# Key and value maps of a neighbourhood attention without border: 54x54 made 48x48, key ranges clamped, no zero fill, late query taps in turn

## The chip, the cores and the metric

The kernel runs as one program on all 8 cores of one Trainium2 chip. The metric is the device time of the slowest core in microseconds. The kernel before was timed three times: 1340.87, 1349.35 and 1351.06 us, median 1349.35. One more execution was profiled; it took 1346.31 us, and its slowest core (core 2) spans 1344.5 us from its first to its last instruction. All rows shown here are of that core.

Each core does the first three layers whole, on the same data as the others. In the fourth layer a core does 12 of the 96 rows of the image. So the first 437 us, of which this document speaks, are the same work on every core.

## The reference, cut to what matters

The image has 128 channels and 96x96 pixels. Layer 0 is an attention over a dilated neighbourhood:

```python
qkv = depthwise_conv3x3(group_norm(x)) + qkv_b         # q, k, v: 8 heads of 16 channels
# KS = 8, STRIDE = 2, DIL = 2
ic = min(i // s * s + (s - 1) // 2, L - 1)             # 2 neighbouring queries share a window
r = ic % d;  ii = ic // d;  Lsub = L // d              # keys lie on the even pixels: 48 x 48
start = min(max(ii - (k - 1) // 2, 0), Lsub - k)       # the window is clamped into the axis
...
logits = q * scale . k[window]                         # 8 x 8 keys for each query
attn = softmax(logits);  out = attn . v[window]
x = x + proj(out)
```

With stride 2 the centre query of each pair is the even one, so keys and values are needed at even rows and columns alone: a map of 48x48 positions. Layers 1 to 3 (message passing over rows, a 3x3 convolution, a deformable convolution) aren't touched by the change.

## The kernel before, in words

**Tiles.** The attention goes over 72 tiles of 8x16 queries, 12 blocks of rows (`tr`) by 6 tiles (`tc`). One tile is 128 queries: two halves of 8x8, each with its own 11x11 range of keys (`KR = KC = 11`), which covers the 8x8 windows of all its queries. Keys of the range that a query doesn't see are masked: the queries and keys carry 22 extra rows in which a sum of large negative numbers falls on them. `window(t)` gives where in the key map the range of half `t` begins.

**The key and value maps.** Both maps are 54x54 (`KP`): the 48x48 positions with a border of 3 all around, so that a range can begin outside of the axis. The keys (`Kst` in SBUF, bf16, in three parts whose sum is the fp32 value, stacked over partitions) need zeros in the border, and so do the values (`values` in DRAM, 54x54 rows of 136 fp32, 544 B each). GpSimd (POOL) writes the zeros: two memsets of the staging buffers `Ksp` (L547), two of the border rows of `Kst` (L561, L562), and one DMA of 2916 rows over all of `values` (L568). Between the DMA of the key masks (L563) and that DMA stands a `g.drain()`.

**Keys.** TensorE makes the key map in six parts of 8 rows (`kv` 0 to 5, L1113), then the value map (6 to 11). For each key part ScalarE (ACT) copies it out (L903, L904), POOL subtracts (L576, `k_rest`), ACT rounds (L887, `kr`), POOL subtracts again (L581, `k_split`), and the DMA queue of SP sends the three parts to DRAM (L451, `k_out`) and from there, stacked, into `Kst` (L461, `k_in`). Two staging buffers go round, so part 2 waits until part 0 has landed (`k_out0`). The order on ACT is written by hand (`L0_ORDER`): kv 0, kv 1, kr 0, load of query band 2, kv 2, kr 1, kv 3, kr 2, band 2, kv 4, kr 3, `root`, kv 5, ... `root` (L882) is a square root that VectorE (DVE) waits for before it scales weights (L1496) and goes on with query band 2.

**Queries.** They are six bands of 16 rows. DVE does the 8 further taps of the 3x3 filter for bands 0 to 3 (L1474). Bands 4 and 5 are POOL's, in the attention: 32 "late taps", one of which is a product (L615) and a sum (L620) over 8 rows, with a `g.drain()` before each. Of these, 4 come before the first tile, then 4 in each block of tiles from block 0 to block 6.

**Per block.** ACT rounds the queries of block tr+2 at tiles 1 and 3 of block tr (L851), each followed by a subtraction on POOL (L597, `query_rest`), and the second round waits for the first subtraction. SP sends them out (L466) and back stacked (L477). POOL also loads the query masks of the next block (L601) at tile 0. In a slot of the loop the engines work on neighbouring tiles: in slot n ACT copies the transposed weights of tile n (L919), takes the exponentials of tile n+1 (L912), and TensorE transposes tile n (L1161), makes scores of tile n+2 (L1149), weighs the values of tile n (L1174).

The functions of POOL, as they stand in the loop:

```python
def prepare(n):
    tr, tc = divmod(n, TC)
    if tc == 0 and 1 <= tr < TR - 1:
        g.wait_ge(S["s_ready"], TC * tr)
        load_masks(tr + 1)
    if tc in (2, 4) and tr < TR - 2:
        query_rest(tr + 2, (tc - 2) // 2)
```

Of the kernel before, what the change touches and what calls it, by code (L numbers as in the profile page):

```python
# [37 lines left out]
SUB = 48  # L38
# [14 lines left out]
PADK = 3  # L53
KP = PADK + SUB + 3
# [3 lines left out]
def window(t):  # L58

    return min(4 * t, PADK + SUB - KS)  # L60

# [24 lines left out]
def attention_masks():  # L86
# [8 lines left out]
    for t in range(TR):  # L95
        for a in range(8):
            start = min(max(4 * t + a // 2 - 3, 0), SUB - KS)
            for r in range(window(t), window(t) + KR):
                if not start <= r - PADK < start + KS:
                    qmask[r % KR, t, :, a, :] = FAR  # L100
                    qmask[KR + r % KC, :, t, :, a] = FAR
# [28 lines left out]
def build_program(nc, d, consts, first, qmask, kmask, xq, kparts, qparts, values, out):  # L130

    with ExitStack() as ctx:
# [99 lines left out]
        zeros = Sxf[0][0:KP, 0:ROWV]  # L232
# [3 lines left out]
        kpart = [[Ksp[i][:, j, :, PADK:PADK + SUB] for j in range(3)] for i in range(2)]  # L236
# [70 lines left out]
        names = """x_in0 x_in1 x_in2 x_in3 w_in c_in cst_in f_in v_zeros v_ones v_zero vt_in0 vt_in1 vt_in2 vt_in3  # L307
# [3 lines left out]
        kst_pads km_in k_rest k_round k_split k_out0 k_out1 k_in ksp_pads q_round q_split q_out q_in0 q_in1 qm_in0 qm_in1  # L311
# [87 lines left out]
        FIRST_TAPS = 4  # L399
# [14 lines left out]
        def _(sp):  # L414
# [33 lines left out]
            for i in range(6 + 1):  # L448
# [4 lines left out]
                if i == 1:  # L453
                    sp.wait_ge(S["kst_pads"], 1)
                if i >= 1:
# [3 lines left out]
                    for slot, part in enumerate(K_PARTS):  # L459
                        at = (PADK + 8 * k) * KP  # L460
# [23 lines left out]
            def values_in(n):  # L484
# [5 lines left out]
                if tc == 0:  # L490

                    last = min((r + KR - 1 - PADK) // 8, 5)
# [49 lines left out]
        def _(g):  # L542

            nc.gpsimd.memset(zeros, 0.0).then_inc(S["v_zeros"], 1)

            for k in Ksp:
                i = nc.gpsimd.memset(k, 0.0)  # L547
            i.then_inc(S["ksp_pads"], 1)

# [9 lines left out]
            g.drain()  # L559
            g.wait_ge(S["kvw_ready"], 2)  # L560
            nc.gpsimd.memset(Kst[0:STACK, :, 0:PADK * KP], 0.0)  # L561
            nc.gpsimd.memset(Kst[0:STACK, :, (PADK + SUB) * KP:], 0.0).then_inc(S["kst_pads"], 1)  # L562
# [3 lines left out]
            g.drain()  # L566
            g.wait_ge(S["v_zeros"], 1)
            g.dma_start(values, zeros.unsqueeze(1).broadcast_to([KP, KP, ROWV])).then_inc(S["v_zero"], 16)  # L568
# [55 lines left out]
            def prepare(n):  # L624
# [7 lines left out]
                k = FIRST_TAPS + len(TAP_TILES) * tr + TAP_TILES.index(tc) if tc in TAP_TILES else len(LATE_TAPS)  # L632
                if k < len(LATE_TAPS):
                    late_tap(k)
            for k in range(FIRST_TAPS):
                late_tap(k)
# [152 lines left out]
        def _(act):  # L789
# [65 lines left out]
            def values_out(i):  # L855
# [10 lines left out]
                act.wait_ge(S["v_zero"], 16)  # L866
                at = PADK + 8 * i
                for a in range(2):
                    act.dma_start(values[at + a:at + 8:2, PADK:PADK + SUB].rearrange("j b c -> b j c"),
# [3 lines left out]
            for what, n in L0_ORDER:  # L873
# [19 lines left out]
                else:  # L893
                    act.wait_ge(S["kv_ps"], n + 1)
                    src = ps[:, 4 + n % 4, 0:384].rearrange("p (a b) -> p a b", b=SUB)
                    if n < 6:
                        if n == 0:
# [937 lines left out]
```

## Time and profile before

| what | us |
|---|---|
| runs shown, median | 1349.35 (1340.87 to 1351.06) |
| profiled execution | 1346.31 |
| its slowest core, span | 1344.5 |
| spans of the eight cores | 1326.0 to 1344.5 |
| first stage: norm, maps, queries | 0 to 140 |
| attention, 72 tiles | 140 to 437 |
| layers 1 to 3 | 437 to 1344.5 |

A row of a timeline gives the start, the duration, the engine, the line, what is written and read, how many instructions are merged, and in square brackets how long the engine was idle before it and what ended that. SPq and ACTq are DMA issues on the queues of SyncE and ScalarE; their duration is that of the issue, not of the transfer.

### The profile page before, as it was taken

To read this page: it belongs to the slowest core of one execution; us is meant where nothing else is said; L and a number is where in the kernel's file an instruction comes from. 1 tells how busy PE (TensorE), PEld (TensorE's weight loads), DVE (VectorE), ACT (ScalarE), POOL (GpSimd) and SP (SyncE) were. 2 spreads that over 40 slices of the span, in tenths; PEclk is the share of its full clock that TensorE was granted. 3 is DMA by queue.
4 is the path that set the end of the run, shared out by engine and by line. 5 is a ranking of instruction groups with operands and counts; after the bars stand their busy time and mean duration, and the time that the engine had idled before them with its cause. 6 is when DMAs were issued, how large, how long until landed. Compare 5 with 4: busy or idle time off the path is not lost.

```text
span 1344.5 us, 34124 instructions; the slowest of 8 cores (1326.0 to 1344.5 us)
## 1 busy us (share of the span) xinstructions
PE 1163.1 (87%) x14848; PEld 993.5 (74%) x14848; DVE 842.8 (63%) x1364; ACT 437.0 (33%) x839; POOL 526.7 (39%) x455
## 2 busy tenths in 40 slices
PE   0978988898998799999999999679794999999997
PEld 0534677787787688888888888345484999999996
DVE  7847677788787211111333333974648999999996
ACT  1234565566565400000200000100014655555542
POOL 2333857765110240000100000774326877777752
PEclk9979888899899899999999999879996999999998
DMA  8679766879681400000000000000000000000000
GB/s 246 138 140 197 165 116 113 141 145 152 126 137 43 174 2 2 2 3 2 2 3 2 3 3 2 1 0 0 0 0 1 1 1 1 7 1 1 7 1 7
DMA packets 69375, 70.29 MB, mean 52 GB/s; under 512 B 21280, under 2 KB 64752, under 8 KB 68585
## 3 DMA queue, kind: packets, MB, share of 16 engines
q1 hardware_dynamic: 53369, 57.49, 20.3%
q0 software_dynamic: 4208, 5.87, 3.0%
q10 hardware_dynamic: 11648, 4.74, 1.6%
q8 instruction: 117, 1.92, 0.6%
q14 instruction: 33, 0.27, 0.1%
HBM read 59.85 MB, written 12.50 MB: 54 GB/s over the span
## 4 chain that ended last, share of the span: by engine, by line
PE 67%; DVE 9%; DMA 8%; issue 7%; POOL 4%; SPq 2%; POOLq 1%; ACT 1%; DVEq 1%; ACTq 1%
PE ps L1236 24%; PE ps L1354 14%; PE ps L1272 6%; PE ps L1339 6%; PE ps L1174 4%; PE ps L1161 4%; DVE pad L1573 4%; DMA pad<-values 3%; POOL work L677 2%; PE ps L1149 2%; PE ps L1305 2%; DMA kparts<-work 2%; PE ps L1203 2%; DMA vec<-in_L_conv_qkv_b 2%; DVE XG L1474 1%
## 5 line engine op out<-in xcount | busy, mean ns | idle before, releaser
L1236 PE MATMUL ps<-pad,w1T 128*64 128x96 f32 x6840 | 326.2, 249 | 34.0 <-DVE pad L1573 34.0
L1236 PEld LDWEIGHTS ps<-pad,w1T 128*64 128x64 f32 x6840 | 290.4, 136 | 68.9 <-DVE pad L1573 67.1
L1354 PE MATMUL ps<-Fwin,pad 128*128 128x176 f32 x1296 | 220.4, 316 | 10.5 <-issue 5.7
L1573 DVE SCALAR_TENSOR_TENSOR pad<-ps,pad 128x96 f32<-128x96 f32 x190 | 49.0, 258 | 283.6 <-PE ps L1236 283.6
L1354 PEld LDWEIGHTS ps<-Fwin,pad 128*128 128x128 f32 x1296 | 196.4, 192 | 12.4 <-issue 7.1
L761 POOL TENSOR_TENSOR pad<-pad 128x768 f32<-128x768 f32 x108 | 160.9, 1490 | 84.6 <-PE ps L1339 65.0
L677 POOL TENSOR_TENSOR work<-pad 128x392 f32<-128x392 f32 (+1 forms) x52 | 72.3, 1423 | 195.2 <-DVE pad L1439 195.2
L1030 ACT ACTIVATE pad<-ps 128x384 f32<-128x384 f32 x216 | 94.4, 488 | 93.2 <-PE ps L1339 92.9
L1509 DVE TENSOR_REDUCE pad<-ps 128x8 f32<-128x968 f32 x72 | 84.0, 1166 | 45.8 <-PE ps L1149 45.4
L1339 PE MATMUL ps<-cst,pad 128*128 128x128 f32 x693 | 98.0, 277 | 12.0 <-POOL pad L761 7.4
L793 ACT ACTIVATE tiny<-tiny 128x1 f32<-128x1 f32 x4 | 0.8, 202 | 319.7 <-DVE tiny L1430 319.7
L919 ACT ACTIVATE pad<-ps 121x512 f32<-121x512 f32 x144 | 79.2, 594 | 65.9 <-PE ps L1161 65.3
L1174 PE MATMUL ps<-pad 121*64 121x17 f32 x2304 | 85.0, 216 | 12.6 <-issue 5.4
L1339 PEld LDWEIGHTS ps<-cst,pad 128*128 128x128 f32 x693 | 84.8, 143 | 14.3 <-POOL pad L761 8.1
L1174 PEld LDWEIGHTS ps<-pad 121*64 121x64 f32 x2304 | 77.9, 144 | 22.4 <-issue 11.7
L1517 DVE TENSOR_TENSOR work<-ps,pad 128x968 f32<-128x968 f32 x72 | 84.0, 1167 | 11.1 <-DMA values<-work 5.4
L1161 PE MATMUL ps<-cst,work 128*121 128x128 f32 x576 | 87.7, 300 | 1.0 <-issue 1.0
L1161 PEld LDWEIGHTS ps<-cst,work 128*121 128x121 f32 x576 | 77.2, 204 | 3.1 <-issue 1.5
L1773 DVE TENSOR_TENSOR wcmT<-ps,wcmT 128x1056 f32<-128x1056 f32 x54 | 67.7, 1254 | 9.2 <-PE ps L1354 8.3
L912 ACT ACTIVATE work<-work 128x968 f32<-128x968 f32 x72 | 72.3, 1003 | 0.8 <-DVE work L1517 0.8
L1773 DVE TENSOR_TENSOR w2T<-ps,wcmT 128x1056 f32<-128x1056 f32 x54 | 67.9, 1258 | 4.5 <-PE ps L1354 1.7
L1149 PE MATMUL ps<-work,pad 118*64 118x121 bf16 x1152 | 54.1, 241 | 18.4 <-DMA pad<-qparts 10.5
(234 smaller groups left out, 1745.6 us busy)
## 6 DMA issues: line engine op xcount, KB each, us to landing
pad<-qparts SPq DMA_DIRECT2D x72, 192.0 KB, 7.1
pad<-values SPq DMA_DIRECT2D x144, 64.3 KB
qparts<-work SPq DMA_DIRECT2D x12, 576.0 KB, 4.0
XG<-in_x SPq DMA_DIRECT2D x4, 1152.0 KB, 13.3
XG<-in_x SPq DMA_DIRECT2D x12, 384.0 KB, 10.3
work<-in_L_conv_feat_s SPq DMA_DIRECT2D x1, 4096.0 KB
work<-kparts SPq DMA_DIRECT2D x36, 108.0 KB, 5.0
pad<-in_qmask POOLq DMA_DIRECT2D x12, 264.0 KB, 6.1
```

The source lines that it names most:

```text
L677: nc.gpsimd.tensor_tensor(dsts[k], d[a], d[b], op).then_inc(ready, 1)
L761: nc.gpsimd.tensor_tensor(PR[c % 2].rearrange("p (s a b) -> p s a b", a=WA, b=WB), HU[par][:, sl, :].unsqueeze(3).broadcast_to([C, CH, WA, ...
L1030: nc.scalar.activation(dst, src, ACT.Copy).then_inc(S["t_ev"], 1)
L1161: i = nc.tensor.transpose(ps[0:KEYS, 4 + j, 128 * q:128 * q + 128], Sx[n % 2][:, 4 * j + q], ident)
L1174: i = mm(ps[64 * e:64 * e + 64, 6 + n % 2, 256 + VW * h:256 + VW * h + VW], PT[0:KEYS, 128 * h + 64 * e:128 * h + 64 * e + 64], VT[n % VBU ...
L1236: m = mm(ps[o, bank, 0:W], w1T[:, t, o], rows[:, src, t:t + W], start=False, stop=(t == 8))
L1339: i = nc.tensor.transpose(ps[0:rows_out, 6 + k % 2, 128 * j:128 * j + 128], s, ident)
L1354: i = mm(ps[:, 3 * (c % 2) + j // 2, 256 * (j % 2):256 * (j % 2) + WINS * CPG], PTS[(2 * c + j // 3) % 4][0:WK, 128 * (j % 3):128 * (j % 3 ...
L1509: V.tensor_reduce(smax[par], sc, AX.X, ALU.max)
L1517: V.tensor_tensor(Sx[par], sc, smax[par].unsqueeze(2).broadcast_to([C, HEADS, KEYS]), ALU.subtract).then_inc(S["s_sub"], 1)
L1573: V.scalar_tensor_tensor(out=rw, in0=ps[:, bank, 0:W].unsqueeze(1), scalar=0.0, in1=rw, op0=ALU.max, op1=ALU.add).then_inc(S["row_new"], 1)
L1773: V.tensor_tensor(GM[c % 2].rearrange("p (s c w) -> p s c w", s=CH, w=WINS), ps[:, 3 * (c % 2):3 * (c % 2) + 3, :].rearrange("p b (s n) -> ...
```

## The change: what it does

The maps are 48x48. `window` begins a range at `4 * t - 3`, clamped at 0 below and at 37 above, so no range leaves the map and no zeros are needed. The memsets, the fill of `values` and the waits on them go, and the two drains around the key mask's DMA with them. Of the masks the comparison with the window drops the 3. Parts of keys are 8x48 = 384 elements instead of 432, contiguous in the staging buffer. The four late taps ahead of the tiles go, and the 32 taps are dealt out from block 0 to block 7, in the same places of a block.

```diff
-PADK = 3
-KP = PADK + SUB + 3
+KP = SUB
 ...
 def window(t):
-    return min(4 * t, PADK + SUB - KS)
+    return min(max(4 * t - 3, 0), SUB - KR)
...
-        kpart = [[Ksp[i][:, j, :, PADK:PADK + SUB] for j in range(3)] for i in range(2)]
+        kpart = [[Ksp[i][:, j] for j in range(3)] for i in range(2)]
...
-        FIRST_TAPS = 4
...
                 if i == 1:
-                    sp.wait_ge(S["kst_pads"], 1)
+                    sp.wait_ge(S["kvw_ready"], 2)
...
-                        at = (PADK + 8 * k) * KP
+                        at = 8 * k * KP
...
-                    last = min((r + KR - 1 - PADK) // 8, 5)
+                    last = (r + KR - 1) // 8
...
-            nc.gpsimd.memset(zeros, 0.0).then_inc(S["v_zeros"], 1)
-            for k in Ksp:
-                i = nc.gpsimd.memset(k, 0.0)
-            i.then_inc(S["ksp_pads"], 1)
             g.wait_ge(S["cst_in"], 16)
...
-            g.drain()
             g.wait_ge(S["kvw_ready"], 2)
-            nc.gpsimd.memset(Kst[0:STACK, :, 0:PADK * KP], 0.0)
-            nc.gpsimd.memset(Kst[0:STACK, :, (PADK + SUB) * KP:], 0.0).then_inc(S["kst_pads"], 1)
             g.dma_start(Kst[STACK:KDIM], kmask.unsqueeze(1).broadcast_to([KR + KC, HEADS, KP * KP])
                         ).then_inc(S["km_in"], 16)
-            g.drain()
-            g.wait_ge(S["v_zeros"], 1)
-            g.dma_start(values, zeros.unsqueeze(1).broadcast_to([KP, KP, ROWV])).then_inc(S["v_zero"], 16)
...
-                k = FIRST_TAPS + len(TAP_TILES) * tr + TAP_TILES.index(tc) if tc in TAP_TILES else len(LATE_TAPS)
+                k = len(TAP_TILES) * tr + TAP_TILES.index(tc) if tc in TAP_TILES else len(LATE_TAPS)
                 if k < len(LATE_TAPS):
                     late_tap(k)
-            for k in range(FIRST_TAPS):
-                late_tap(k)
             for n in range(TILES0):
                 prepare(n)
...
                 act.wait_ge(S["vt_ev"], i + 1)
-                act.wait_ge(S["v_zero"], 16)
-                at = PADK + 8 * i
+                at = 8 * i
...
                     if n < 6:
-                        if n == 0:
-                            act.wait_ge(S["ksp_pads"], 1)
...
             v.wait_ge(S["kv_ps"], 12)
-            v.wait_ge(S["v_zero"], 16)
```

The order of POOL, from its first multiplication (`w1T`, the key weights, L553 before and L544 now) to the first two subtractions of keys, before:

```order
9 L553 TENSOR_TENSOR w1T<-work,cst 128x128x9 [waits c_in,cst_in]
10 L553 TENSOR_TENSOR w2T<-work,cst 128x128x9
11 L561 MEMSET work 96x8x162 [waits kvw_ready]
12 L562 MEMSET work 96x8x162
13 L563 DMA work<-in_kmask 22x8x2916
14 L568 DMA values<-work 2916x1x136 [waits v_zeros]
15 L576 TENSOR_TENSOR stats<-stats,work 128x384 [waits kv_ev]
16 L576 TENSOR_TENSOR work<-work 128x384 [waits kv_ev]
```

and now:

```order
7 L544 TENSOR_TENSOR w1T<-work,cst 128x128x9 [waits c_in,cst_in]
8 L544 TENSOR_TENSOR w2T<-work,cst 128x128x9
9 L551 DMA work<-in_kmask 22x8x2304 [waits kvw_ready]
10 L561 TENSOR_TENSOR stats<-stats,work 128x384 [waits kv_ev]
11 L561 TENSOR_TENSOR work<-work 128x384 [waits kv_ev]
```

Between the key mask's DMA and the first subtraction nothing is left.

The order of POOL from the mask load of block 1 to that of block 2 (`work<-wcmT` and the sum into `XG` after it are one late tap, a 128x12x8x8 or a lone 128x768 with `work<-XG` is a `query_rest`) was:

```order
34 L601 DMA pad<-in_qmask 22x8x768
35 L615 TENSOR_TENSOR work<-wcmT,qw 128x768
36 L620 TENSOR_TENSOR XG<-XG,work 128x768
...
45 L615 TENSOR_TENSOR work<-wcmT,qw 128x768
46 L620 TENSOR_TENSOR XG<-XG,work 128x768
47 L597 TENSOR_TENSOR XG<-XG,work 128x12x8x8
48 L615 TENSOR_TENSOR work<-wcmT,qw 128x768
49 L620 TENSOR_TENSOR XG<-XG,work 128x768
50 L597 TENSOR_TENSOR work<-XG,work 128x768
```

and is now:

```order
29 L586 DMA pad<-in_qmask 22x8x768 [waits kv_ps]
30 L600 TENSOR_TENSOR work<-wcmT,qw 128x768 [waits band_ready]
31 L605 TENSOR_TENSOR XG<-XG,work 128x768
32 L600 TENSOR_TENSOR work<-wcmT,qw 128x768 [waits band_ready]
33 L605 TENSOR_TENSOR XG<-XG,work 128x768
34 L582 TENSOR_TENSOR XG<-XG,work 128x12x8x8 [waits q_round]
35 L600 TENSOR_TENSOR work<-wcmT,qw 128x768 [waits band_ready]
36 L605 TENSOR_TENSOR XG<-XG,work 128x768
37 L582 TENSOR_TENSOR work<-XG,work 128x768 [waits q_round]
```

Six taps stood ahead of the first `query_rest` of block 2 (rows 35 to 46), now two.

## Rows read from the trace of the kernel before

**Rows 1.** Busy time by stage, core 2: us of each engine, PE clock, DMA share

```profile
0.00:140.00 140.00, 91.58 (x295) 51.35 (x296) 96.88 (x87) 43.01 (x56) 48.04 (x35) 0.93 0.83 184
140.00:437.00 297.00, 265.96 (x4246) 228.74 (x4244) 225.45 (x428) 185.09 (x318) 140.25 (x92) 0.91 0.69 124
437.00:1344.50 907.50, 805.55 (x10308) 713.43 (x10308) 520.47 (x850) 208.86 (x467) 338.43 (x328) 0.96 0.03 9
```

**Rows 2.** Timeline of POOL, from the zero fill to the third part

```profile
50.64 1.94 POOL L568 DMA_DIRECT2D values<-work  x1 [13.21 <-issue]
52.55 2.12 POOL L576 TENSOR_TENSOR stats<-stats,work 128x384 f32<-128x384 f32 x1
76.43 0.89 POOL L576 TENSOR_TENSOR stats<-stats,work 128x384 f32<-128x384 f32 x1 [17.02 <-ACT work L904]
```

**Rows 3.** Timeline of ACT, key parts 0, 1, 2 and the root

```profile
42.18 0.59 ACT L904 ACTIVATE work<-ps,vec 128x384 bf16<-128x384 f32 x1
48.37 0.58 ACT L904 ACTIVATE work<-ps,vec 128x384 bf16<-128x384 f32 x1
75.29 0.58 ACT L903 ACTIVATE stats<-ps,vec 128x384 f32<-128x384 f32 x1 [20.05 <-DMA kparts<-work]
88.60 0.20 ACT L882 ACTIVATE tiny<-tiny 128x1 f32<-128x1 f32 x1
```

**Rows 4.** Chain of waits, the first two key parts: start, us, what

```profile
59.44 15.75 DMA kparts<-work
78.20 2.90 DMA kparts<-work
```

**Rows 5.** DMA issues from 30 to 110, then 140 to 437: count, KB, us to landing

```profile
values<-work POOLq DMA_DIRECT2D x1, 1549.1 KB, 24.3
wcmT<-in_xq ACTq DMA_DIRECT2D x1, 864.0 KB, 22.9
bandB<-in_xq ACTq DMA_DIRECT2D x1, 864.0 KB, 8.2
...
pad<-in_qmask POOLq DMA_DIRECT2D x10, 264.0 KB, 5.9
```

**Rows 6.** Timeline of DVE, query band 1 and the root's reader

```profile
53.85 16.64 DVE L1474 SCALAR_TENSOR_TENSOR XG<-bandB,qw,XG 128x1536 f32<-128x1536 f32 x8
88.83 0.16 DVE L1492 RECIPROCAL tiny<-tiny 128x1 f32<-128x1 f32 x1 [18.28 <-ACT tiny L882]
```

**Rows 7.** Timeline of POOL, attention blocks 0 and 1

```profile
158.09 1.65 POOL L597 TENSOR_TENSOR XG<-XG,work 128x768 f32<-128x768 f32 x1
168.45 0.68 POOL L601 DMA_DIRECT2D pad<-in_qmask  x1
178.89 1.46 POOL L615 TENSOR_TENSOR work<-wcmT,qw 128x768 f32<-128x768 f32 x1 [9.76 <-issue]
185.84 1.64 POOL L597 TENSOR_TENSOR XG<-XG,work 128x768 f32<-128x768 f32 x1
209.63 1.64 POOL L597 TENSOR_TENSOR XG<-XG,work 128x768 f32<-128x768 f32 x1
```

**Rows 8.** Timeline of ACT, query rounds of blocks 0 and 1

```profile
150.66 0.83 ACT L851 ACTIVATE work<-XG 128x768 bf16<-128x768 f32 x1
159.77 0.84 ACT L851 ACTIVATE work<-XG 128x768 bf16<-128x768 f32 x1 [0.85 <-POOL XG L597]
187.51 0.84 ACT L851 ACTIVATE work<-XG 128x768 bf16<-128x768 f32 x1 [6.10 <-POOL XG L597]
```

**Rows 9.** Timeline of PE, slots 9 to 15

```profile
178.18 1.13 PE L1161 MATMUL ps<-cst,work 128*121 128x128 f32 x8
179.24 0.69 PE L1149 MATMUL ps<-work,pad 118*64 118x121 bf16 x16
191.39 1.91 PE L1161 MATMUL ps<-cst,work 128*121 128x128 f32 x8
212.89 0.62 PE L1149 MATMUL ps<-work,pad 118*64 118x121 bf16 x8 [5.42 <-issue]
```

More of the change, by code:

```diff
@@ L98, in attention_masks @@
             for r in range(window(t), window(t) + KR):
-                if not start <= r - PADK < start + KS:
+                if not start <= r < start + KS:
                     qmask[r % KR, t, :, a, :] = FAR
@@ L231, in build_program @@
               for x in (stats[:].rearrange("p a b -> p (a b)"), Sxf[1])]
-        zeros = Sxf[0][0:KP, 0:ROWV]
         kf = [x.rearrange("p (a b) -> p a b", b=SUB)
               for x in (stats[:].rearrange("p a b -> p (a b)")[:, 0:VB], Sxf[0][:, ROWV:ROWV + VB])]
-        kpart = [[Ksp[i][:, j, :, PADK:PADK + SUB] for j in range(3)] for i in range(2)]
+        kpart = [[Ksp[i][:, j] for j in range(3)] for i in range(2)]
         PT = carve(HEADS * 128)
@@ L304, in build_program @@
         OH = flatc[:, CH * WINS * CPG:CH * WINS * CPG + SAMP * WINS]
-        names = """x_in0 x_in1 x_in2 x_in3 w_in c_in cst_in f_in v_zeros v_ones v_zero vt_in0 vt_in1 vt_in2 vt_in3
+        names = """x_in0 x_in1 x_in2 x_in3 w_in c_in cst_in f_in v_ones vt_in0 vt_in1 vt_in2 vt_in3
         gn_stats gn_mean gn_var gn_sd gn_apply gn_dve_apply l1c_var l1c_sd
@@ L310, in build_program @@
         band_zero band_in0 band_in1 q_scaled gq_ps band_ready q_ready kv_ps kv_ev
-        kst_pads km_in k_rest k_round k_split k_out0 k_out1 k_in ksp_pads q_round q_split q_out q_in0 q_in1 qm_in0 qm_in1
+        km_in k_rest k_round k_split k_out0 k_out1 k_in q_round q_split q_out q_in0 q_in1 qm_in0 qm_in1
         x_back s_ready vt_ps vt_ev vt_out0 vt_out1 s_sub p_ready pt_ps pt_ev o_ready o_norm ot_ps ot_ev pj_ps l0_x
@@ L865, in values_out @@
                 act.wait_ge(S["vt_ev"], i + 1)
-                act.wait_ge(S["v_zero"], 16)
-                at = PADK + 8 * i
+                at = 8 * i
                 for a in range(2):
-                    act.dma_start(values[at + a:at + 8:2, PADK:PADK + SUB].rearrange("j b c -> b j c"),
+                    act.dma_start(values[at + a:at + 8:2].rearrange("j b c -> b j c"),
                                   vS[i % 2][SUB * a:SUB * (a + 1)].rearrange("p j h d -> p j (h d)")
```

## The prediction, made before the changed kernel was run

> **What bounds the kernel now.** I read the busy table by stage first. Layers 1 to 3 take 907.5 us with the DMA engines at 3%, nothing of the change runs there, and I carry that stage over unchanged. The change can act in the first 140 us, where no engine is busy all the time (DVE 96.88, PE 91.58), and in the attention, 297 us in which PE is busy for 266 [rows 1]. So the question is which waits end last in these two stages.
>
> In the first stage the reader should follow the key parts. ACT has copied out part 0 at 42.77 and part 1 at 48.95, yet POOL makes its first subtraction at 52.55. It stood for 13.21 us between the DMA of the key mask and that of the zero fill, where the program has only a drain [rows 2, 3]. The landing of the mask's transfer is what the drain waited for, by its length; the 52.55 then comes from 50.64 plus the issue of 1.94. Next, part 0 leaves at 59.44 and needs 15.75 us to DRAM, while the second part needs 2.90 [rows 4]. In that time the zero fill (1549 KB, 24.3 us to landing) and the load of query band 2 (22.9 us) are under way; the next load of the same size took 8.2 [rows 5]. ACT waits 20.05 us for this transfer before it takes part 2 at 75.29, and through the hand-written order that delays the root at 88.60. DVE sits idle for 18.28 us before it, with two query bands still to filter [rows 3, 6]. From there the order is DVE's taps, the next band load, the values' way to DRAM, and the first tiles. All of it hangs on the root, so I move it as one piece.
>
> In the attention I looked at who stops PE. POOL begins the first query subtraction of block 2 at 158.09, although ACT's rounding was there from 151.49; POOL was still at the late taps. It then runs block after block without rest: mask load, 9.76 us in the drain, two taps, subtraction at 185.84. ACT waits 6.10 us for that subtraction [rows 7, 8]. PE falls idle with it and comes back at the lower of its clock levels: the eight transposes of a tile take 1.91 us instead of 1.13 [rows 9].
>
> **The change part by part.**
>
> *Start of the key parts.* POOL is free for part 0 at 42.8. The first subtraction (2.1) is over long before part 1 comes at 48.95. Three subtractions took 59.44 - 52.55 = 6.9 us, the first of them 2.12, so the two that follow part 1 take 4.8 and part 0 leaves at 53.8 instead of 59.44: 5.6 us earlier [rows 2 to 4].
>
> *First transfer without the fill.* It now meets the band load alone, which waits for DVE's end of band 0 (53.85 before, and a little later now that POOL works beside it) and is issued just after [rows 6]. The bounds are 2.90 us (alone) and 8.2 (as long as the whole load). I take 4.5, nearer to the lone one since the part is first in line. ACT then takes part 2 at 58.3, which is 17 us earlier.
>
> *What is given back.* From part 2 to the root it took 88.60 - 75.29 = 13.3 us, with subtractions of 0.89 us, because DVE was idle [rows 2, 3]. Now DVE is in band 1 until about 72, and beside DVE a subtraction takes 2.1 to 2.4 us (2.12, and half of 4.8). Four of them lie in this piece: 4 x 1.5 = 6.0 us. The root comes at 58.3 + 13.3 + 6.0 = 77.6, that is 11 us earlier. The bounds of this term: with 2.90 for the transfer and two of the four at 0.89 it is 15.6, which I cut to 13.5, since PE has its own six-part rhythm and would then be the later one; with 8.2 it is 7.3.
>
> The Trainium skill (SBUF — State Buffer, Who interferes with whom) says that a DVE instruction with two SBUF inputs and a GpSimd one that reads SBUF lock each other out for the whole instruction. A tap of DVE takes about 2 us (16.64 over eight); by that rule a subtraction would last up to 0.89 + 2.08 = 3.0, four of them 8.3 more, and this term would be 8.7. The trace has 2.12 to 2.4, and I stay with it.
>
> *Memsets, shorter parts.* The memsets of staging and border stand before POOL's wait for inputs or for the DMA; after the change the mask's DMA starts a little earlier, and nobody waits for it before the tiles. Parts of 768 B per row instead of 864, and a mask 19% smaller, save tenths in transfers. I count both as nothing; what hides the mask is the whole rest of the stage; without that cover its landing would cost the 13.21 us that the drain saw.
>
> *The waits moved.* SP now waits for both multiplied weights, which POOL has done before the mask's DMA. For block 0 the values wait for part 1 as well as part 0; both are out long before SP comes to them, because it waits there for all twelve convolutions. Nothing is queued later by that.
>
> *Taps in turn.* Relative to the start of the tiles, the subtraction of block 2 no longer stands behind six taps but behind two, and goes with ACT's rounding: 151.49 instead of 158.09 on the old time axis, 6.6 us earlier. The second one waits for ACT's round at tile 3, 159.77 on this axis, takes 1.65, one tap of 3.5 follows, and the mask load comes at 165.0 to 165.8 rather than 168.45: the lead is down to 3 us. The drain after it took 9.76 because it coincided with the queries of block 2 on SP's queue; ahead of those it should land in the median of 5.9, which would bring the lead to 7. Two taps (178.89 to 185.84, 6.95 us) later comes the subtraction for which ACT waited 6.10 us [rows 5, 7, 8]. So that wait shrinks to between 0 and 2.7, and with it goes up to 0.8 us per operation group from PE's slower clock, about 2 us [rows 9]. After that POOL needs 209.63 - 185.84 = 23.8 us per block with four taps, and the whole attention averages 297 / 12 = 24.75 per block: POOL can't let PE run away, but its lead is kept [rows 1, 7]. The last block of taps moves from block 6 to 7, where POOL used to recover; at 23.8 against 24.75 it costs nothing, at most 1. I take 5.5 us, bounds -1 and 8.
>
> *PE's own gap.* In the middle of the scores of slot 15 PE stands for 5.42 us with no wait in the program [rows 9]. It stays, as I see nothing that removes it.
>
> **Sum.** 11 + 5.5 = 16.5 us off 1346.31, the profiled execution's own time: 1329.8. The median of the three runs is 3 us above that execution and the lowest 5 below; the four together average 1346.9. I forecast 1330 us.
>
> **Rivals.**
>
> *The fill was not what held the first part (15%).* The band load is what took 22.9 us, and the first part still needs its 15.75: it lands at 69.6, then 13.3 to 14 us to the root at 83.5, a gain of 5. With the taps 10.5, so 1336. For it: both transfers were under way together, and the trace can't split them. Against: the same load took 8.2 beside key parts [rows 5].
> The Trainium skill (DMA: Bandwidth & Descriptors, Anatomy of one DMA — SWDGE path) puts such a DMA at 2.0 us plus bytes over 436 GB/s. By that the fill would be over in 5.6 us, before the first part left, and this rival would hold. The row has 24.3, so I give it no more than this.
>
> *Taps in turn bring nothing (15%).* POOL is a throughput bound of 23.8 us per block, and moving four taps from the front to the end moves the wait, from slot 9 to slot 15, where PE's gap of 5.42 had covered POOL's subtraction of 209.63. The first stage's 11 us alone remain: 1335.
>
> *The gain is swallowed by the transfers in the tiles (11%).* The queries' and values' transfers end each block's wait; if they meet more traffic when started earlier, 10 to 16 us come back over twelve blocks: 1336 to 1348, I say 1343.
>
> *Reading the keys gets slower (4%).* Ranges now begin at odd bf16 elements (4t - 3) with rows 96 B apart, in place of multiples of 4 and 108 B. If the 16 score matmuls of a tile (0.69 us) took double, 72 x 0.69 = 50 us come on, less the 16.5: 1379, slower. It decides from 16.5 / 72 = 0.23 us per tile. Against it: the last half of a row of tiles begins at 43, odd, in the old map too, and its tile (scores of tile 11, at 179.24) took the usual 0.69 [rows 9]. The other way in which it could lose is a late last tap of band 5, for which ACT's round at tile 49 would wait; POOL has two tiles in hand there.
>
> **How the numbers follow.** My forecast has 55%, 1322 to 1337 on its own: upper ends 13.5 + 8 give 1325, less the scatter of 3, lower ends 7.3 + 1.5 give 1337. For 8 in 10 I reach up to 1343, which takes in the rivals with one gain and half of the third, and down to 1320. A measurement of this kernel can tell about 1% from no change, here 13.5 us off 1349.35, so below 1335.9. Of the forecast nine tenths lie there, of the first two rivals a good third each: 0.60 faster. Within 1%: 0.33. Slower: 0.07, for the slower keys and what I haven't seen.
>
> **What would show it.** Right, if the first subtraction of keys stands at 43 and not at 52.5, the first part leaves at 54 and lands within 5 us, the root is at 76 to 80, the first exponential comes 10 to 12 us earlier than before, the wait of ACT for the subtraction in slot 9 is under 3 us, and the last tile ends 14 to 19 us earlier than before. Wrong in the first term if a transfer of the first part of over 8 us, or a PE gap before the value map, stands in the chain of waits. Wrong in the second if ACT's wait in slot 9 is about 6 us again. Wrong in the carried-over stage if it isn't 907 us long. The score matmuls of a tile at more than 0.9 us would show the slower side.

## The result and the profile after

| | before | after |
|---|---|---|
| median of the runs, us | 1350.2 (1340.87 to 1354.04, 4 runs) | 1334.76 (1330.26 to 1370.93, 4 runs) |
| ratio of the times | | 0.9874 [0.9835, 0.9912] |
| profiled execution, us | 1346.31 | 1330.26 |
| span of its slowest core | 1344.5 (core 2) | 1328.4 (core 4) |

In some executions the cores of one die ran at a lower clock and took up to 8% longer (here the one of 1370.93); such runs are in the medians but in no ratio and in no mean below. The kernel became 1.3% faster, 15.4 us by the medians. It was timed again later with more runs (e11 below): ratio 0.9903 [0.9869, 0.9937].

Lines of the changed kernel stand some 20 lower than in the rows of before: the key subtractions are L561 and L566, `query_rest` is L582, the mask load L586, a late tap L600 and L605, ACT's query round L834, `root` L864.

**Where the time came from.** Busy time by stage, slowest core, with the stages cut 15 us earlier than in [rows 1] (stage from:to, its length, busy us and count of PE, PE's weight loads, DVE, ACT, POOL, then PE clock, DMA share, GB/s):

```profile
0.00:125.00 125.00, 87.87 (x300) 49.00 (x301) 95.63 (x87) 44.74 (x57) 44.17 (x31) 0.98 0.86 190
125.00:422.00 297.00, 270.82 (x4242) 233.54 (x4239) 227.29 (x430) 183.52 (x317) 138.41 (x91) 0.88 0.65 122
422.00:1328.40 906.40, 805.61 (x10308) 713.34 (x10308) 520.08 (x848) 208.47 (x466) 338.16 (x328) 0.96 0.03 9
```

PE issues 4242 matmuls in the middle stage (4246 before) and 10308 in the last (10308 before), so the cuts fall at the same work within a us or two. On these two cores the first stage is 15.0 us shorter, the attention is as long as it was, and layers 1 to 3 are 1.1 us shorter. In the mean of the cores, below, tile 0 to tile 71 takes 4.8 us longer than before (1.3 in e11, the same kernel again). The second part of the change, the late taps in turn, has not shortened the stage in which it acts.

The same, in the mean over the eight cores of the profiled executions (us; from the timelines of ACT):

| | before | after | gain |
|---|---|---|---|
| ACT takes key part 2 | 74.9 | 56.3 | 18.6 |
| root | 88.4 | 73.6 | 14.8 |
| exponential of tile 0 | 141.8 | 123.5 | 18.3 |
| exponential of tile 4 | 159.2 | 145.0 | 14.2 |
| exponential of tile 71 | 423.5 | 410.0 | 13.5 |
| span | 1335.3 | 1324.1 | 11.2 |

**The first stage.** POOL at the first key parts (start, duration, engine, line, what it writes and reads, idle time before and what ended it):

```profile
34.58 0.81 POOL L551 DMA_DIRECT2D work<-in_kmask  x1 [0.31 <-POOL w2T L544]
42.38 2.12 POOL L561 TENSOR_TENSOR stats<-stats,work 128x384 f32<-128x384 f32 x1 [6.99 <-ACT work L884]
48.56 2.11 POOL L561 TENSOR_TENSOR work<-work 128x384 f32<-128x384 f32 x1 [4.05 <-ACT work L884]
50.63 2.42 POOL L566 TENSOR_TENSOR work<-stats,work 128x384 bf16<-128x384 f32 x1
...
62.98 2.43 POOL L566 TENSOR_TENSOR work<-work 128x384 bf16<-128x384 f32 x1
69.50 0.91 POOL L561 TENSOR_TENSOR work<-work 128x384 f32<-128x384 f32 x1 [4.09 <-ACT work L884]
```

Nothing stands between the mask's DMA and the first subtraction, which waits for ACT alone, at 42.38 instead of 52.55 [rows 2]. Part 0 leaves on SP's queue at 53.08. Then ACT, and DVE behind the root:

```profile
41.24 0.58 ACT L883 ACTIVATE stats<-ps,vec 128x384 f32<-128x384 f32 x1 [2.01 <-PE ps L1093]
47.43 0.58 ACT L883 ACTIVATE work<-ps,vec 128x384 f32<-128x384 f32 x1 [5.14 <-PE ps L1093]
...
59.83 0.58 ACT L883 ACTIVATE stats<-ps,vec 128x384 f32<-128x384 f32 x1 [10.94 <-PE ps L1093]
68.37 0.58 ACT L883 ACTIVATE work<-ps,vec 128x384 f32<-128x384 f32 x1 [7.08 <-DMA kparts<-work]
75.61 0.20 ACT L864 ACTIVATE tiny<-tiny 128x1 f32<-128x1 f32 x1
```

```profile
75.84 0.16 DVE L1472 RECIPROCAL tiny<-tiny 128x1 f32<-128x1 f32 x1 [6.86 <-ACT tiny L864]
129.96 1.17 DVE L1496 TENSOR_TENSOR work<-ps,pad 128x968 f32<-128x968 f32 x1 [10.09 <-DMA values<-work]
```

Before part 2, at 59.83, the row names PE as what ended ACT's wait. It wasn't PE. ACT takes parts 0 and 1 as PE ends them, 6.19 us apart, so PE is done with part 2 at about 53.6, and what it ends just before 59.83 is part 3. The transfer of part 0 was issued at 53.08, and the DMA issues from 52 to 54.5 (count, KB, us to landing) put its landing at 59.7:

```profile
wcmT<-in_xq ACTq DMA_DIRECT2D x1, 864.0 KB, 7.6
kparts<-work SPq DMA_DIRECT2D x1, 288.0 KB, 6.6
```

So ACT still waits for part 0's transfer before part 2, 10.94 us instead of 20.05 [rows 3], and it is still on the path. On seven of the eight cores ACT takes part 2 within 0.12 us of that landing; on core 6 it waits for DVE's end of band 0, which the band load stands behind. The transfer takes 5.6 to 6.6 us on the four cores where the band load (`wcmT<-in_xq`) was issued ahead of it, as here, and 2.3 to 2.5 us on the four where part 0 went first; the mean is 4.3.

DVE's idle time before the root falls from 18.28 [rows 6] to 6.86 us. The second row shows what is late next: at tile 1 DVE waits 10.09 us for the values to reach DRAM, 5.4 before (7.0 to 10.8 over the cores, 3.3 to 6.4 before). That is most of why the gain of 18.3 us at tile 0 is 14.2 at tile 4.

**The attention.** POOL in blocks 1 to 3:

```profile
152.58 0.68 POOL L586 DMA_DIRECT2D pad<-in_qmask  x1
160.90 1.46 POOL L600 TENSOR_TENSOR work<-wcmT,qw 128x768 f32<-128x768 f32 x1 [7.64 <-issue]
...
178.55 0.68 POOL L586 DMA_DIRECT2D pad<-in_qmask  x1
185.65 1.46 POOL L600 TENSOR_TENSOR work<-wcmT,qw 128x768 f32<-128x768 f32 x1 [6.43 <-issue]
...
202.92 0.68 POOL L586 DMA_DIRECT2D pad<-in_qmask  x1
209.59 1.46 POOL L600 TENSOR_TENSOR work<-wcmT,qw 128x768 f32<-128x768 f32 x1 [6.00 <-issue]
```

After each mask load POOL stands in the drain ahead of the next tap for 6 to 8 us. From mask to mask it needs 26.0 and 24.4 us, then 24.0. The tiles could go faster: tiles 6 to 12, where POOL is hardly late yet (0.55 us on this core, below), take 20.8 to 21.3 us on every core. ACT's second rounds, which wait for POOL's first subtraction:

```profile
169.52 0.84 ACT L834 ACTIVATE work<-XG 128x768 bf16<-128x768 f32 x1 [0.55 <-POOL XG L582]
...
194.24 0.84 ACT L834 ACTIVATE work<-XG 128x768 bf16<-128x768 f32 x1 [3.80 <-POOL XG L582]
...
218.19 0.84 ACT L834 ACTIVATE work<-XG 128x768 bf16<-128x768 f32 x1 [2.39 <-POOL XG L582]
```

At tile 9 the wait is down from 6.10 us [rows 8] to 0.55. At tiles 15 and 21 it is back. What all engines waited for, summed over the attention (engine, line and what it waited for; us in total, times, longest), after on its core 4:

```profile
POOL work L600 <- issue: 49.6, 23, 7.9
POOL XG L582 <- ACT work L834: 31.9, 3, 11.0
...
ACT work L834 <- POOL XG L582: 15.4, 6, 4.9
```

and before on its core 2:

```profile
POOL work L615 <- issue: 40.0, 21, 9.8
POOL XG L597 <- ACT work L851: 39.5, 4, 18.3
...
ACT work L851 <- POOL XG L597: 8.7, 4, 6.1
```

Between two cores this is a loose comparison. Over all eight, ACT's wait for that subtraction sums to 10.5 us before (6.8 to 20.2) and 8.9 after (2.4 to 15.4). The shares of the chain that ended last, the whole program, after:

```profile
PE 64%; DVE 9%; issue 7%; POOLq 6%; POOL 6%; DMA 3%; ACT 2%; DVEq 1%; ACTq 1%; SPq 0%
```

"issue", POOLq and POOL together are 19% of it. From 110 to 330 us they are 71% of the chain on this core, and 72 to 95% on five others: taps, their drains and the wait in them. On cores 0 and 7 PE's matmuls and the transfers of values and queries hold the chain there.

### The profile page after: what moved, and what is told of

Read it like the earlier page. It is cut to its first block, busy times and chain, and to the rows that moved or that the text cites. A ratio compares the mean times of both kernels' runs of the same rounds, so it can differ in the third digit from the quotient of the medians.

```text
span 1328.4 us, 34109 instructions; the slowest of 8 cores (1313.9 to 1328.4 us)
## 1 busy us (share of the span) xinstructions
PE 1164.3 (88%) x14848; PEld 995.9 (75%) x14848; DVE 843.0 (63%) x1364; ACT 436.7 (33%) x839; POOL 520.7 (39%) x449
## 4 chain that ended last, share of the span: by engine, by line
PE 64%; DVE 9%; issue 7%; POOLq 6%; POOL 6%; DMA 3%; ACT 2%; DVEq 1%; ACTq 1%; SPq 0%
PE ps L1216 25%; PE ps L1334 14%; PE ps L1252 6%; PE ps L1319 6%; DVE pad L1552 4%; POOLq L603 3%; POOLq L599 3%; POOL XG L605 3%; POOL work L660 2%; PE ps L1154 2%; PE ps L1093 2%; PE ps L1141 2%; PE ps L1285 2%; DMA vec<-in_L_conv_qkv_b 2%; DVE XG L1454 1%
## 5 line engine op out<-in xcount | busy, mean ns | idle before, releaser
L1216 PEld LDWEIGHTS ps<-pad,w1T 128*64 128x64 f32 x6840 | 290.4, 136 | 68.9 <-DVE pad L1552 67.1
L1154 PE MATMUL ps<-pad 121*64 121x17 f32 x2304 | 88.5, 219 | 11.6 <-ACT pad L899 6.9
L1154 PEld LDWEIGHTS ps<-pad 121*64 121x64 f32 x2304 | 81.5, 150 | 21.6 <-issue 14.2
L1319 PEld LDWEIGHTS ps<-cst,pad 128*128 128x128 f32 x693 | 85.2, 144 | 14.2 <-POOL pad L744 8.1
L1208 PE MATMUL ps<-ones,shiftd 128*64 128x96 f32 x760 | 64.1, 247 | 2.6 <-DVE pad L1419 2.6
## 6 DMA issues: line engine op xcount, KB each, us to landing
XG<-in_x SPq DMA_DIRECT2D x4, 1152.0 KB, 13.7
```

What stands on the lines that cost most here:

```text
L1154: i = mm(ps[64 * e:64 * e + 64, 6 + n % 2, 256 + VW * h:256 + VW * h + VW], PT[0:KEYS, 128 * h + 64 * e:128 * h + 64 * e + 64], VT[n % VBU ...
L1216: m = mm(ps[o, bank, 0:W], w1T[:, t, o], rows[:, src, t:t + W], start=False, stop=(t == 8))
L1319: i = nc.tensor.transpose(ps[0:rows_out, 6 + k % 2, 128 * j:128 * j + 128], s, ident)
```

## The experiments

The table gives the median and the range in us and the ratio to the kernel before, which was timed beside the others in each of three sessions: e1, e2, e3 and e6; e4, e5, e8 and e9; e10 to e13. The last column is a finer measure, the span averaged over the eight cores and the executions that are in the ratio, less the same of the kernel before in that session; single executions of one kernel scatter in it by 1.2 to 3.8 us (standard deviation), and each changed kernel has 3 to 10 of them. The kernel before had medians of 1351.98, 1352.57 and 1359.82 us in the three sessions. The third ran on another chip, so its times compare among themselves alone, and differences between sessions are good to some 2 us at best.

| | median | ratio [95%] | mean span against before |
|---|---|---|---|
| e1 maps only | 1332.76 (1329.51 to 1338.31) | 0.9881 [0.9851, 0.9911] | -16.6 |
| e2 taps only | 1352.2 (1348.74 to 1374.94) | 1.0017 [0.9981, 1.0052] | +1.0 |
| e3 masks on SP | 1329.24 (1327.26 to 1331.05) | 0.9857 [0.9789, 0.9926] | -22.0 |
| e6 no taps | 1327.83 (1320.86 to 1336.93) | 0.9848 [0.9749, 0.9948] | -23.4 |
| e4 fill back | 1337.99 (1334.06 to 1343.28) | 0.9905 [0.9872, 0.9938] | -10.8 |
| e5 drain back | 1334.63 (1331.62 to 1413.01) | 0.9905 [0.987, 0.9941] | -14.0 |
| e8 masks on SP, first taps | 1329.15 (1323.26 to 1333.45) | 0.9831 [0.977, 0.9892] | -22.4 |
| e9 as e8, queries earlier | 1324.07 (1317.74 to 1405.19) | 0.9838 [0.9736, 0.994] | -26.6 |
| e10 drain and fill back | 1356.7 (1354.34 to 1425.43) | 0.9991 [0.9956, 1.0026] | -2.2 |
| e11 the changed kernel again | 1345.94 (1335.18 to 1436.37) | 0.9903 [0.9869, 0.9937] | -15.8 |
| e12 = e9 again | 1336.57 (1326.18 to 1424.52) | 0.9845 [0.9807, 0.9883] | -27.0 |
| e13 as e9, no first taps | 1333.95 (1328.18 to 1337.77) | 0.9814 [0.9772, 0.9856] | -24.6 |

**The two halves of the change, e1 and e2.** e1 is the changed kernel with the four first taps put back:

```diff
+        FIRST_TAPS = 4
-                k = len(TAP_TILES) * tr + ...
+                k = FIRST_TAPS + len(TAP_TILES) * tr + ...
+            for k in range(FIRST_TAPS):
+                late_tap(k)
```

> The change without its second part: maps of 48x48 and no fill, but four late taps ahead of the tiles and the rest in blocks 0 to 6, as before. Theory A (the taps in turn are worth nothing, since GpSimd sets the pace of a block in either order): within 3 us of the whole change, so 12 to 18 us below the kernel before; from tile 4's exponential to tile 71's 265 us, as before (264.3) and after (265.0). Theory B (the prediction's: the first stage 11, the taps 5.5): 5.5 us above the whole change, tiles 4 to 71 about 5 us longer than after.

e2 is the kernel before with `FIRST_TAPS = 0`.

> The kernel before with its late taps in turn (none ahead of the tiles, last ones in block 7), maps and fill untouched. Theory A: within 3 us of the kernel before. Theory B: 5.5 us below it. If the last block of taps costs more than the first one gave, it would be above it by 1 to 4.

The maps alone give -16.6 us, the whole change gave -15.8 in e11. The taps alone give +1.0, ratio 1.0017 [0.9981, 1.0052]. Both ways of taking the halves apart say that dealing the taps out in turn is worth nothing, within 2 us. From tile 4 to tile 71 the cores' mean is 264.3 us before, 268.3 in e2, 262.1 in e1, 265.0 after. That is no sign of harm either: the changed kernel itself has 262.4 in e11, so single profiles scatter by some 3 us.

**Drain and fill, e5, e4, e10.** What was the first stage's gain made of? e5 puts back one drain behind the key mask's DMA:

```diff
             g.dma_start(Kst[STACK:KDIM], kmask...).then_inc(S["km_in"], 16)
+            g.drain()
```

> The changed kernel with the drain behind the key mask's DMA back, no fill. GpSimd's first subtraction would come at about 48.5 to 50 instead of 42.4, when the mask has landed; as part 1 is there at 48.5 anyway, part 0 leaves 2 to 4 us later than at 53.1. Theory A: root and whole 1 to 4 us later than in the changed kernel. Theory B: 5 us or more.

e4 puts back the fill, 2916 rows of 544 B, into a DRAM tensor of its own that nobody reads, without a drain:

```diff
             g.dma_start(Kst[STACK:KDIM], kmask...).then_inc(S["km_in"], 16)
+            g.wait_ge(S["v_zeros"], 1)
+            g.dma_start(scratch, zeros.unsqueeze(1).broadcast_to([54, 54, ROWV])).then_inc(S["v_zero"], 16)
```

> The changed kernel with the zero fill's traffic back: the same 2916 rows of 544 B, written by GpSimd's queue behind the key mask, to a DRAM tensor of their own, without the drain. Theory A (traffic: the first key part's transfer waits among the fill's packets, 15.7 us before against 2.4 to 6.8 after): part 0 lands about 8 us later, ACT takes part 2 at 63 to 70 instead of 56.3 (mean of the cores), the root comes 6 to 11 us later than 73.6, and the whole is 6 to 11 us slower than the changed kernel. Theory B (what cost was GpSimd's standing in the drain, and the band load held the first part): root within 2 us of 73.6, the whole within 2 us of the changed kernel.

e10 has both, the drain ahead of the fill.

> The changed kernel with both the drain behind the key mask's DMA and, behind it, a fill of 2916 rows of 544 B into a DRAM tensor of its own (nobody reads it), so that the fill starts when it did before, with part 0 behind it. The fill started 15 us earlier and without the drain gave a transfer of part 0 of 8.95 us and a root at 75.7 (mean over cores); the drain alone gave 2.33 us and 74.9. Theory A (the two together were the whole of the first term: drain delays the subtraction, and the fill then lies exactly under part 0 and the band load): first subtraction at 50 to 52.5, transfer of part 0 of 13 to 17 us, root at 86 to 89 in the mean of the cores, time 1347 to 1352, so as the kernel before. Theory B (the fill costs part 0 only some 6 us, the rest of the 15.75 came from the larger mask and parts or the border): transfer 8 to 10 us, root at 79 to 82, time 1339 to 1343.

| | drain | fill | root, mean of the cores | mean span against before |
|---|---|---|---|---|
| changed kernel (e11) | no | no | 73.7 | -15.8 |
| e5 | yes | no | 74.9 | -14.0 |
| e4 | no | yes | 75.7 | -10.8 |
| e10 | yes | yes | 84.1 | -2.2 |
| before | yes | yes | 88.4 | 0 |

Neither of the two was expensive by itself at the root, 1.2 and 2.0 us. In the time they cost 1.8 and 5.0, across sessions. Together they cost 10.4 at the root and 13.5 in the time. For e4 both theories had missed: the root was expected 6 to 11 us later, or not moved at all. The traces tell why. e5, the first subtraction (POOL) and part 0's transfer (chain of waits: start, us, what):

```profile
44.71 1.92 POOL L562 TENSOR_TENSOR stats<-stats,work 128x384 f32<-128x384 f32 x1 [11.21 <-issue]
```

```profile
53.33 2.33 DMA kparts<-work
```

The drain is there, 11.21 us, but it ends only about 1 us after ACT would have released the subtraction (ACT's copy ends at 43.6 on this core's axis), and that subtraction is over at 46.6, before part 1 comes at 49.8. Part 0 leaves at 53.33 and lands in 2.33. e4, the fill and the same transfer:

```profile
35.13 1.97 POOL L556 DMA_DIRECT2D scratch<-work  x1
```

```profile
51.82 8.95 DMA kparts<-work
```

The fill starts at 35.13, takes 23.5 us to land, and is nearly done when part 0 goes: it meets its tail, 8.95 us (2.8 to 10.6 over the cores). e10, the same two, and its DMA issues from 30 to 90 (count, KB each, us to landing):

```profile
44.85 1.94 POOL L557 DMA_DIRECT2D scratch<-work  x1 [12.10 <-issue]
```

```profile
53.07 15.27 DMA kparts<-work
```

```profile
scratch<-work POOLq DMA_DIRECT2D x1, 1549.1 KB, 23.3
wcmT<-in_xq ACTq DMA_DIRECT2D x1, 864.0 KB, 16.2
bandB<-in_xq ACTq DMA_DIRECT2D x1, 864.0 KB, 7.4
work<-in_kmask POOLq DMA_DIRECT2D x1, 792.0 KB, 14.2
```

The drain has moved the fill from 35 to 45, so that it lies over part 0's whole way and over the band load: 15.27 us, as in [rows 4] (15.75), and the band load takes 16.2. What the drain cost was not its own wait. It set the time at which the next transfer began. On all eight cores of the kernel before and all eight of e10, part 0 lands 0.2 to 0.3 us after the fill does, whether it left 4.6 or 9.6 us after the fill was issued. So in these kernels the landing of the fill sets when ACT can take part 2: at 74.6 before, 70.4 in e10 (means of the cores). In e4 the fill has landed at 55.2 to 60.1, about when part 0 lands without it.

The root of e10, 84.1, is 4.3 us ahead of the kernel before's and lies between the two theories. The fill's landing is 4.2 us ahead too: the mask's DMA is issued 4.1 us earlier in the mean of the cores (two memsets of 1.18 us each, L561 and L562 before, are gone from in front of it), the mask lands 3.2 us earlier, and the fill behind it starts 3.2 us earlier. No run took memsets and mask (792 KB where it was 1002) apart, and in the time they show as 2.2 us, hardly more than the scatter.

**What holds POOL in the attention, e3 and e6.** e3 moves the query masks from block 2 on to SP's queue, as bf16 input, right behind the queries that SP sends out for that block:

```diff
+                if tr >= 2:
+                    sp.wait_ge(S["s_ready"], TC * (tr - 1))
+                    sp.dma_start(Qst[tr % 2][STACK:KDIM], qmask[...]...).then_inc(S[f"qs_in{tr % 2}"], 16)
...
-                if tc == 0 and 1 <= tr < TR - 1:
-                    g.wait_ge(S["s_ready"], TC * tr)
-                    load_masks(tr + 1)
```

> The changed kernel, with the query masks of blocks 2 to 11 read as bf16 by SyncE's queue, right behind the queries going out, instead of by GpSimd's. GpSimd's drain ahead of a tap then has no transfer to wait for (5.0 to 7.9 us in each of seven blocks). Theory A (GpSimd's block of 24.7 us bounds blocks 1 to 7): its block falls to 18 us, blocks 1 to 7 go at PE's and the queries' pace of 22 to 24, tiles 4 to 71 take 250 to 258 us instead of 265, the whole 7 to 15 us less than the changed kernel. Theory B (PE and the transfers of queries and values set the pace): within 4 us of the changed kernel.

e6 leaves the arithmetic of the late taps out, and with it the second of the two drains of each tap, so queries of bands 4 and 5 are filtered with one tap of nine; masks and the drain behind them stay where they are:

```diff
-                nc.gpsimd.tensor_tensor(tapped, bandr[b % 2][...], qw[...], ALU.mult)
-                g.drain()
-                i = nc.gpsimd.tensor_tensor(x, x, tapped, ALU.add)
+                i = nc.gpsimd.memset(tapped[:, 0:1, 0:1], 0.0)
```

> The changed kernel without the 32 late taps' arithmetic (product and sum left out, their drains and signals stay), so query bands 4 and 5 are filtered with one tap of nine. Theory A: GpSimd is no bound any more, tiles 4 to 71 take 245 to 258 us, which is also the most that any order of the taps could give; the rest of the kernel is unchanged, so 7 to 20 us less than the changed kernel. Theory B: within 4 us of it.

With the masks away from POOL the kernel gives -22.0 us, 5.4 more than e1 in the same session and 6.2 more than e11, a little less than the 7 to 15 that were expected; with no taps at all -23.4, no more than that within the scatter. In e6 the drains behind the masks still cost 36.8 us (49.6 after), and POOL is no bound all the same. So neither the 32 taps nor the masks' transfers were too much for POOL by themselves, only both in one period, and taking either away gives all there is to have from POOL, some 6 us. The masks are the part that can be moved. (e3 also halves their bytes, by bf16 input; no run took that apart from the queue.) What POOL waited for in e3, from 125 to 415 us:

```profile
POOL XG L586 <- ACT work L834: 66.7, 10, 14.3
POOL work L586 <- ACT work L834: 32.0, 10, 7.9
POOL work L604 <- issue: 2.7, 17, 0.2
```

The drains ahead of the taps cost 2.7 us where they cost 49.6, and POOL now waits for ACT in each of the ten blocks. ACT's wait for POOL is in no core's list of e3 any more. The chain of e3 from 110 to 330 us, by line:

```profile
by line: PE ps L1157 21.9%; PE ps L1144 20.2%; PE ps L1132 12.5%; PE ps L1186 8.5%; issue 5.6%; PE ps L1181 5.6%; DMA values<-stats 5.4%; DMA pad<-qparts 4.8%; DMA values<-work 4.5%; PE ps L1166 2.0%; DMA qparts<-work 1.7%; SPq L478 1.4%; A
```

It is PE's, and the transfers of values and queries are next. From tile 4 to 71 the cores need 254.2 us in the mean (255.9 in e6), 265.0 after and 262.4 in e11.

**A version that beats both, e8, e9, e12, e13.** e8 is e3 with the four first taps back.

> Maps without border and no fill, query masks of blocks 2 to 11 from SyncE's queue as bf16, and four late taps ahead of the tiles as before. If the taps in turn cost 3 to 4 us in tiles 4 to 71 (after against the maps alone 265.0 to 262.1, taps alone against before 268.3 to 264.3) also where GpSimd has slack, this is 2 to 4 us below the run with the masks on SyncE and taps in turn (1329.2). If they cost only because GpSimd was the bound, the two are equal within 2 us.

It gives -22.4 against e3's -22.0: with a POOL that has room, the place of the taps doesn't matter. e9 is e8 with each block's queries sent by SP one tile earlier:

```diff
-                tr, tc = divmod(n - VBUFS + 2, TC)
+                tr, tc = divmod(n - VBUFS + 3, TC)
```

> The same, and SyncE sends and fetches the queries of a block one tile earlier (3.3 us more for two transfers, which end a block's wait on PE in the traces). If PE's waits at the first tiles of a block are for these transfers, tiles 4 to 71 get 5 to 15 us shorter than in the run without it. If they are gaps of PE's own instructions without a wait in the program (issue), it changes by less than 3 us.

It was the fastest so far, but only three executions stand in its ratio. From tile 4 to 71 it has 252.8 us, 5.2 less than e8 and 1.4 less than e3, which doesn't decide between its two theories. So it went again beside the changed kernel itself.

> The changed kernel itself once more, with more rounds, beside the two that move the queries: 1328 to 1336 us, ratio 0.985 to 0.990. It is the measure for the next two.

> The version with the query masks on SP's queue, four late taps ahead of the tiles and the queries' transfers one tile earlier, once more. If its 1324 us were no chance: 1318 to 1328, 8 to 12 us under the changed kernel of the same call. If the gain was scatter: within 4 us of it.

> As the last one, but with the late taps in turn (none ahead of the tiles, block 0 to 7), masks on SP and queries one tile earlier. If POOL without the masks has room (23 us of 24.7 no longer spent in drains), where the four taps stand makes no difference: 1318 to 1328 and within 4 us of the last. If the taps of block 7 cost anything by themselves, 3 to 5 us longer than the last.

By the ratios e12 is 0.6% or 8 us under the changed kernel of the same session, by the mean spans 11.2, which is the 8 to 12 that was expected; the level of all times was some 9 us higher than expected, for the kernel before as well. e13 lies under e12 by the ratios and 2.4 us over it by the mean spans: no difference. They take 1.6 to 1.9% off the kernel before, where the changed kernel takes 1.0%. How much of it comes from sending the queries earlier isn't settled: e9 against e8 is 4.2 us, from three executions and four that scatter by 1.3 and 3.8 us, and e3 had no run beside e12. The chain of e12 from 110 to 330 us shows the next bound:

```profile
by line: DMA pad<-values 20.8%; PE ps L1160 12.5%; PE ps L1147 10.9%; DMA qparts<-work 8.1%; DMA values<-work 6.8%; SPq L479 6.6%; PE ps L1135 6.4%; PE ps L1189 4.5%; issue 4.0%; SPq L499 3.3%; PE ps L1184 2.8%; PE ps L1169 2.0%; ACT work L
```

The loads of values into the tiles, `pad<-values`, have the place that POOL had.

## Why the prediction came out as it did

The time lay in the range, 4.8 us above the forecast of 1330, and faster, the side that had 0.60. The sum of 16.5 us met 16.1 on the profiled execution's own time. But it met it by two errors that cancel, which is luck: its terms were 11 and 5.5, the measured ones 15 (at the root, mean of the cores) and 0.

*First subtraction and departure.* Forecast 42.8 and 53.8, measured 42.38 and 53.08. Right.

*First transfer.* Forecast 4.5 us, between 2.90 and 8.2. The mean of the cores is 4.3, but as two groups, 2.3 to 2.5 and 5.6 to 6.6, by whether part 0 or the band load went first. I had taken the part to be first in line; on half of the cores, the slowest among them, it wasn't (6.6 us), and there my sign "within 5 us" failed. In e11 it went first on all eight.

*From part 2 to the root.* Here the first term was mis-sized. I lengthened the 13.3 us to 19.3, with four subtractions at the price of those beside DVE; measured are 75.61 - 59.83 = 15.8. Two of the four ran at 2.06 and 2.43 us, the next at 0.91, as DVE had finished band 1 at 68.9 and stood idle until the root. On cores 0, 2 and 5, where part 2 came at 52.6 to 54.1, the piece is 18.8 to 19.4 us, as forecast; the mean of all eight is 17.3. In the mean of the cores part 2 comes at 56.3 rather than 58.3 and the piece is 2 us shorter than forecast, so the root stands at 73.6 rather than 77.6, 14.8 us earlier rather than 11. The upper bound, 13.5 after a cut for PE's rhythm, was too low as well, and the cut had no ground: PE was through with each of parts 2 to 4 before ACT could take it, on every core (53.6 against 59.83 for part 2 here).

The exclusive lock for the whole instruction (the Trainium skill, SBUF — State Buffer, Who interferes with whom) would have made that term 8.7 us. In the trace a subtraction takes 0.91 us with DVE idle and at most 2.46 beside DVE's taps on any core, not the 3.0 worked out from that rule, and the term is 14.8.

*The fill as the cause.* Right. e10 brings 15.27 us back with the fill nearly at its old time. The rival that the band load held the part falls with it: that load took 7.6 us in the changed kernel, 16.2 in e10. What the band load does cost the part, where it goes first, is the step from 2.3 to some 6 us. The estimate of 5.6 us for the fill from the rate that the Trainium skill states (DMA: Bandwidth & Descriptors, Anatomy of one DMA — SWDGE path) is met by none of its three appearances, 24.3, 23.5 and 23.3 us. What I had not seen is that drain and fill are one cost. I gave the drain 5.6 us of gain at part 0's departure; by itself it was worth 1.2 at the root.

*Taps in turn, -5.5 us. This step failed.* Its sign that I named beforehand, ACT's wait in slot 9 under 3 us, came true (0.55), and the term was still zero. I had taken a wait of one core in one slot, 6.10 us on the slowest core, as what the whole kernel pays. The sum of such waits over blocks is the thing that counts, and it went from 10.5 to 8.9 us in the mean of the cores. My sentence that POOL "can't let PE run away, but its lead is kept" is the wrong one. The 24.75 us that I set against POOL's 23.8 is an average that holds the waits for POOL already. Where POOL isn't late a block of tiles took 21 us, and in e3, where POOL holds nobody up, blocks 2 to 7 took 22.8 us in the mean. Against that, with a period of 24 to 26 us, a lead of a few us is used up within two blocks. The wait came back at tile 15 (3.80) and tile 21 (2.39). That was my second rival in its own words, "moves the wait, from slot 9 to slot 15". It had 15%. Its time of 1335 is the median measured, 1334.76, but with 11 us for the first stage where 15 were measured, so that agreement is luck too.

I also took the wait in the drain, 9.76 us in the first block, for a collision that would go to 5.9. It is 7.64, 6.43 and 6.00 in the rows above, with landings of 8.1, 6.9 and 6.5 us. It was the larger lever in the same rows: removing it (e3) gave what I had hoped of moving the taps.

*PE's own gap.* I left it in. In the changed kernel the gap in the middle of a tile's scores at this place is 1.5 us. It is no fixed cost of the place. Why it shrank was not tested, and its cause is open.

*Other signs.* The mask is 21% smaller (2304 positions for 2916), not 19%; nothing hung on it. The tile's 16 score matmuls take 0.66 to 0.69 us, the start at odd elements costs nothing. The last tile comes 13.5 us earlier in the mean where 14 to 19 was forecast. The first exponential comes 18.3 earlier in the mean, where the text had 10 to 12. Layers 1 to 3 are 906.4 us long on the slowest core, 907.5 forecast; by the means of single executions they are 914.1 after and 911.8 before, a difference that I can't tell from scatter.

## What to carry to other kernels

A drain or a wait ahead of a transfer is to be priced by what the transfer then falls on, not by its own length: here 1.2 us at the root alone, 10.4 together with a fill that was itself worth 2.0. A stall seen once on the slowest core is to be summed over all blocks and cores before it becomes a term, and the producer's period is to be set against what the consumer would need without that wait, here 21 us, not against the average that contains it, 24.75. If the producer's is the longer one, freeing one slot of it only moves the stall; ask what in its period is wait. On an engine that drains between dependent instructions, as POOL does here, try its DMAs on another queue: here that gave 5 to 6 us. And a trace's name for what ended a wait is to be held against the times: ACT's 10.94 us were put down to PE, which had been done for 6 us.

## What the runs showed of the hardware

A `g.drain()` on GpSimd waited for the landing of a DMA which that engine had issued, not only for its arithmetic: 7.64 and 6.43 us of idle time behind masks whose landings took 8.1 and 6.9 us from the issue, 12.10 us behind the key mask (14.2 to landing, e10), and 0.2 us or less in 17 drains of e3, where the masks came from another queue. In the changed kernel the tap behind such a drain begins 0.2 us after the mask has landed.

A short transfer that was issued under a long one landed with it: part 0, 288 KB, landed 0.2 to 0.3 us after the fill of 1549 KB on all 16 cores of the kernel before and e10, where it took 13.7 to 20.0 us. Without the fill it took 2.3 to 2.5 us ahead of the 864 KB band load and 5.6 to 6.6 behind it.

The first tiles of the changed kernel run at a lower TensorE clock. On the slowest core DVE's wait of 10.09 us at tile 1 holds PE up, then

```profile
126.76 1.04 PE L1141 MATMUL ps<-cst,work 128*121 128x128 f32 x8
...
132.22 1.14 PE L1141 MATMUL ps<-cst,work 128*121 128x128 f32 x8 [1.98 <-ACT work L892]
...
138.72 1.78 PE L1141 MATMUL ps<-cst,work 128*121 128x128 f32 x8
```

The same eight transposes take 1.04 us before it and 1.78 at 138.72, after the stop; the granted clock is 0.93 from 126 to 130 us and 0.50, the lower of the two levels, from 134 to 139. In the mean of the cores tiles 0 to 4 are granted 0.81 where before it was 0.91, and PE is busy for 18.8 us in them instead of 16.9. So some 2 us of what the first stage gained went back as clock. In the rest, tiles 4 to 71, there is nothing of the kind: PE is busy for 242.7 us before, 244.9 after and 240.4 in e11.
